# First input rows requested during constant set-up, row maxima in their own buffer, and pick rows loaded by two queues

## The edit

The constants' block gets a SyncE program, which issues the loads of the first 512 rows of `x` and of the first q weights; before, they were issued at the start of the projection's block. `row_max` is one buffer that lives through all attention phases, where before it was allocated in each core phase. In the cross core VectorE waits for the projection's stores only after its first 28 tiles of maxima. The eight copies of pick rows into the k stacks are issued by SyncE for half 0 and by ScalarE for half 1.

```diff
-def make_constants(nc, s, c):
+def make_constants(nc, s, c, first):
     ...
+        @block.sync
+        def _(sp):
+            load_first(sp, first)
 ...
-                    if not a.after:
-                        load_first(sp, a)
                     wait_for_core(sp, a)
 ...
-        row_max = sb("row_max", [P, 2, TT, HEADS_AT_ONCE])
+        row_max = a.row_max
 ...
-                def load_picks(sp):
+                def load_picks(engine, half):
 
-                    sp.wait_ge(s.picks_made, 1)
+                    engine.wait_ge(s.picks_made, 1)
                     picks = pick_rows[MAX_ROW:STACK_ROWS].bitcast(F32).rearrange("p (h f) n -> p f h n", f=HALVES)
                     for slot in range(STACK_SLOTS):
-                        for half in range(HALVES):
-                            r = half * HALF_ROWS
-                            sp.dma_start(k_stack[slot][r + PRODUCT_ROWS : r + ALL_ROWS].bitcast(F32), picks[:, half]).then_inc(s.picks_loaded, 16)
+                        r = half * HALF_ROWS
+                        engine.dma_start(k_stack[slot][r + PRODUCT_ROWS : r + ALL_ROWS].bitcast(F32), picks[:, half]).then_inc(s.picks_loaded, 16)
 ...
                     if cross:
-                        load_picks(sp)
+                        load_picks(sp, 0)
                     send_max(sp, 0)
 ...
                     if cross:
                         nc.scalar.activation(pick_rows[...], c.pick[...]...).then_inc(s.picks_made, 1)
+                        load_picks(act, 1)
 ...
-                    wait_for_projection(dve, a)
+                    if causal:
+                        wait_for_projection(dve, a)
                     for i in range(N16):
                         tile_max(0, i)
                     for i in range(a.lead):
                         tile_max(1, i)
+                    if cross:
+                        wait_for_projection(dve, a)
 ...
-        make_constants(nc, s, c)
         raw0 = sa("raw0", [P, KD * D])
+        row_max = sa("row_max", [P, 2, TT, HEADS_AT_ONCE])
 ...
-        layer = dict(scratch=scratch, body=4, carried=carried, xt0=xt0, raw0=raw0)
+        layer = dict(row_max=row_max, scratch=scratch, body=4, carried=carried, xt0=xt0, raw0=raw0)
 ...
+        make_constants(nc, s, c, first)
```

## The program it belongs to

```python
x = x + attn(_layernorm(x), w_qkv, w_out)                 # 16 heads of 32, causal
x = x + xattn(_layernorm(x), ctx, pos, pos, Wq, Wkv, Wout, bout)
x = x + ffn(x, ...)       # rms, q/k/v, rope, causal attention, router, 8 experts, shared MLP

def xattn(...):           # 32 heads of 16, not causal
    q = rope((x @ Wq)...); k, v = split(ctx @ Wkv); k = rope(k)
    w = softmax(einsum('bqhd,bkhd->bhqk', q, k) * scale)
    return einsum('bhqk,bkhd->bqhd', w, v).reshape(...) @ Wout + bout
```

## Where the time went without the edit

| | us |
|---|---|
| median of three runs | 2267.69 (2266.1 to 2270.49) |
| profiled execution, its own time | 2264.66 |
| profiled execution, span | 2262.8 |
| PE (TensorE) busy | 2050.2 (91%) |
| DVE (VectorE) busy | 1236.0 (55%) |
| ACT (ScalarE) busy | 880.9 (39%) |
| POOL (GpSimd) busy | 707.4 (31%) |

### One profiled run, no edit

One profiled execution on the slowest core, in us unless ns is written; L12 is line 12 of the kernel. 1 busy time (PEld: TensorE's weight loads), 2 busy tenths in 40 slices (PEclk: granted clock), 3 DMA queues, 4 the chain that ended last, 5 costly groups with the idle time before them and its releaser, 6 DMA issues. The chain is left out here.

```text
span 2262.8 us, 31473 instructions
## 1 busy us (share of the span) xinstructions
PE 2050.2 (91%) x10679; PEld 1371.7 (61%) x10679; DVE 1236.0 (55%) x2679; ACT 880.9 (39%) x1662; POOL 707.4 (31%) x610
## 2 busy tenths in 40 slices
PE   6998999877689999996987999969999988899998
PEld 5876666565433434334776666657888777565554
DVE  5546666477689798875876666534323242222221
ACT  3335544343368676773333544424222211011111
POOL 0004655256513232322554655501000000133332
PEclk9997999989789999997997999989999998999999
DMA  5457765355644546444457766461112053333332
GB/s 191 169 199 157 161 153 125 115 184 211 250 116 117 138 115 151 102 126 118 175 198 227 153 155 153 105 238 58 47 47 75 1 213 119 106 62 58 63 66 36
DMA packets 150514, 297.15 MB, mean 131 GB/s; under 512 B 24338, under 2 KB 42900, under 8 KB 149332
## 3 DMA queue, kind: packets, MB, share of 16 engines
q1 hardware_dynamic: 112772, 241.77, 36.6%
q10 hardware_dynamic: 28848, 34.74, 6.0%
q0 software_dynamic: 8736, 18.62, 4.5%
HBM read 181.55 MB, written 102.50 MB: 126 GB/s over the span
## 5 line engine op out<-in xcount | busy, mean ns | idle before, releaser
L1168 ACT ACTIVATE cross_c_prob<-bank 128x512 f32<-128x512 f32 x512 | 270.9, 598 | 117.9 <-PE bank L1007 116.8
L1207 DVE TENSOR_REDUCE cross_c_row_max<-bank 128x2 f32<-128x1024 f32 x256 | 300.0, 1212 | 29.3 <-PE bank L976 22.7
L1589 PE MATMUL bank<-moe_hT,moe_w 128*128 128x512 f32 x1056 | 259.8, 403 | 2.2 <-DVE moe_hT L1831 2.2
L1007 PE MATMUL bank<-stack 56*128 56x512 f32 (+4 forms) x768 | 234.4, 429 | 20.8 <-DMA stack<-rotary_c_max_rows 7.9
L976 PE MATMUL bank<-stack 48*128 48x512 f32 (+4 forms) x768 | 212.5, 457 | 37.2 <-PEq L70 19.7
L1589 PEld LDWEIGHTS bank<-moe_hT,moe_w 128*128 128x128 f32 x1056 | 205.4, 196 | 46.8 <-DVE moe_hT L1831 2.6
L1007 PEld LDWEIGHTS bank<-stack 56*128 56x128 f32 (+1 forms) x768 | 119.6, 193 | 151.3 <-ACT cross_c_prob L1168 70.0
L1677 PE MATMUL bank<-moe_w_e,moe_hT_e 128*128 x624 | 194.5, 465 | 2.3 <-DMA moe_w_e<-in_experts_packed 1.9
L976 PEld LDWEIGHTS bank<-stack 48*128 48x128 f32 (+1 forms) x768 | 104.6, 202 | 121.3 <-DVE cross_c_row_max L1207 53.3
L1203 DVE CUSTOM_DVE_ANT_0 first_c_masked<-bank,later 128x128 f32<-128x128 f32 (+3 forms) x256 | 115.8, 486 | 78.0 <-PE bank L976 77.0
L1677 PEld LDWEIGHTS bank<-moe_w_e,moe_hT_e 128*128 128x128 f32 x624 | 116.2, 191 | 64.3 <-issue 6.3
(11 more groups left out here) (344 smaller groups left out, 4037.8 us busy)
## 6 DMA issues: line engine op xcount, KB each, us to landing
moe_w_e<-in_experts_packed SPq DMA_DIRECT2D x8, 2176.0 KB, 9.0
qk_parts<-first_p_parts SPq DMA_DIRECT2D x32, 512.0 KB, 2.7
stack<-qk_parts SPq DMA_DIRECT2D x64, 256.0 KB, 6.8
qk_parts<-cross_p_parts SPq DMA_DIRECT2D x32, 512.0 KB, 2.7
stack<-qk_parts SPq DMA_DIRECT2D x256, 64.0 KB, 2.5
qk_parts<-rotary_p_parts SPq DMA_DIRECT2D x32, 512.0 KB, 2.7
moe_raw<-in_shared_packed SPq DMA_DIRECT2D x11, 768.0 KB, 11.0
stack<-qk_parts SPq DMA_DIRECT2D x16, 512.0 KB, 5.2
```

Source lines behind the costliest of these rows:

```text
L1007: last = nc.tensor.matmul(bank[:, 0 : S - q0], k_stack[slot][r : r + ALL_ROWS, at, m * P : (m + 1) * P], q_stack[slot][r : r + ALL_ROWS, a ...
L1168: nc.scalar.activation(probability(g, step // HEADS_AT_ONCE, step % HEADS_AT_ONCE), psum[bank_at["score", n]][:, 0 : S - q0], ACT.Exp).the ...
L1207: nc.vector.tensor_reduce(row_max[:, g % 2, m, j - 1 : j + 1], c.banks[:, first : first + WIDE, :], AX_X, ALU.max).then_inc(s.max_done, 1)
L1589: last = nc.tensor.matmul(psum[bank][:], weights(pa, f, k), hT[p % 2][:, pb, k, :], start=m == 0, stop=m == len(steps) - 1)
```

## On the chip

Change in run time: -0.27%.

The kernel after took 2259.65 us (median of 20 runs, 2249.73 to 2268.81) and the kernel before 2265.38 us (20 runs on the same chip, 2258.56 to 2273.51). The ratio is 0.9973 with a 95% interval of 0.996 to 0.9986: 3 to 9 us less. Forecast were 2261.7 us and a gain of 6.0 us.

A forecast was written before the change was run, and what follows sets the result against it. The prediction took both changed places as bound by latency, not by TensorE, with chains of first loads or first maxima. It summed 4.3 + 1.7 = 6.0 us, so 2267.7 - 6.0 = 2261.7 us, range 2258 to 2266.

The forecast's parts named there:

- The start, forecast at 4.3 us: Program start: SyncE can issue the first rows' load at about 0.89 us instead of 5.21, gaining 4.3 us.
- VectorE's wait for the projection's stores: Start of the cross core: without this wait VectorE's nine reductions, and so the max rows, start 1.9 us earlier.
- this start carries on to the first exponential and the end of the core: Cross core: TensorE and VectorE are full afterwards, so the 1.9 us earlier start lasts to its end, counted at 1.7 us.
- the 0.2 us for the loads: Cross core: delay by loads of values and weights in the same queues, lowering 1.9 us to the counted 1.7.
- four issues of pick rows instead of eight on SyncE make room: Cross core: eight issues hold SyncE until 620.83 us, four until 617.9, freeing it for max rows sent at 619.8.
- The sum, 6.0 us: Whole kernel: 4.3 us at the start plus 1.7 us in the cross core, from 2267.7 to 2261.7 us.

## Looking back

### Why the prediction was right in its sum and wrong in one term

The main cause of the gain is the early first load. Issued at 0.81 us of the program instead of 5.21, it moved the first statistics from 10.76 to 6.52 us and the first projection matmul from 21.91 to 17.67: 4.2 us. With the early load alone (and `row_max` in its own buffer) the kernel took 2259.61 us against 2268.57 (ratio 0.9953, 0.9934 to 0.9971). With everything else of the change but not the early load it took 2266.01 against 2268.57 (ratio 0.9984, 0.9966 to 1.0002), which can't be told from no change.

**The start, forecast at 4.3 us: right.** The step was that SyncE can issue the load when the other engines begin the constants' block, that the barrier at 5 us comes before the landing, and that nothing else holds the chain. The rows landed 4.24 us earlier (10.76 - 6.52) and the first matmul moved by the same 4.24. It lasted through the projection: ScalarE's load of the first core's output weights was issued at 171.1 to 171.8 us in the three traced kernels without the early load, and at 166.3 to 167.3 in the five with it.

**That VectorE's wait for the projection's stores was worth 1.9 us of its start in the cross core: nearly right.** VectorE began its maxima 0.83 us after TensorE's first score matmul and not 2.57, so 1.74 us earlier.

**That this start carries on to the first exponential and the end of the core, counted at 1.7 us: wrong.** TensorE's second pass, and with it the first exponential, needs the max rows, small transfers that are issued when the first maxima are done. The prediction said that they follow the maxima, and took off 0.2 us for loads in the same queues. From the first score matmul to the first exponential it measured 20.46 us after and 19.06 before: the maxima came 1.74 us earlier, and TensorE then waited 2.80 us for the max rows to land, where before it did not wait for them. The same kernel with ScalarE's loads of the output weights (1 MB) and the bias row put behind the fourth exponential had no such wait, and the interval measured 17.31 us, 1.75 less than before. Its time, 2262.3 us against 2268.55 (ratio 0.997), is that of the full change within the noise. So the mechanism holds where the transfers keep up, and the term that failed is the 0.2 us for the loads: they cost 3.15 us (20.46 - 17.31).

**That four issues of pick rows instead of eight on SyncE make room: right for the issue, wrong for what follows.** The issue time did halve (5.89 us for eight, 3.04 for four), and the max rows went out 12.41 us after the first score matmul instead of 13.35 with eight issues on SyncE and the maxima started early. But they landed later. With the maxima started early and all picks on SyncE the first exponential came after 18.32 us, with two queues after 20.55 (20.46 with the early load too).

The runs show two things that the delay needs. One stands in front of the max rows: without the output weights there, two queues gave 17.31 us, with the stack load still right behind. The other stands behind them: with the weights in front but the next stack's load held back until the max rows had landed, two queues gave 18.64 us (and a kernel of 2254.77 us against 2268.55). With all picks on SyncE both were there as well, and TensorE waited only 0.67 us: the max rows went out 0.94 us later and yet landed earlier. So the delay of the full change takes all three, the weights in front, the picks in two queues and the stack load behind. All picks on SyncE with the weights put later was not run, so whether the split gains anything then is open.

Stretches of 2 us, 16 and 18 us after the first score matmul, show how the transfers fare (their limits, length, busy time of PE, PEld, DVE, ACT and POOL, then granted clock, DMA share, GB/s). Before:

```profile
623.54:625.54 2.00, 1.33 (x6) 0.49 (x6) 2.00 (x3) 0.00 (x0) 0.00 (x0) 0.50 0.41 115
625.54:627.54 2.00, 1.73 (x6) 0.59 (x6) 2.00 (x3) 0.94 (x2) 0.00 (x0) 0.50 0.59 152
```

After:

```profile
616.33:618.33 2.00, 0.79 (x2) 0.29 (x2) 2.00 (x3) 0.00 (x0) 0.00 (x0) 0.50 0.75 133
618.33:620.33 2.00, 0.34 (x2) 0.37 (x4) 0.27 (x1) 0.00 (x0) 0.00 (x0) 0.50 0.99 131
```

With the output weights put behind the fourth exponential:

```profile
612.85:614.85 2.00, 1.93 (x6) 0.79 (x6) 2.00 (x3) 0.69 (x2) 0.00 (x0) 0.50 0.45 128
614.85:616.85 2.00, 1.65 (x5) 0.83 (x5) 2.00 (x3) 0.82 (x2) 0.00 (x0) 0.50 0.53 140
```

Before, the DMA engines were busy for 0.41 and 0.59 of the time and moved 115 and 152 GB/s; after, for 0.75 and 0.99, and moved only 133 and 131. About the same was moved by packets that took longer. From 616.33 us until the matmul at 619.99, only SyncE's queue moved anything (320 packets, 0.47 MB); ScalarE's, with the weights and its four picks, had emptied. So the late max rows were not waiting for ScalarE's picks at that time, and why SyncE's packets then took longer is not shown. The DMA view of the first 20 us of the cross core (KB each, median us from issue to landing) says the same of the stack's transfers. Before:

```profile
stack<-qk_parts SPq DMA_DIRECT2D x6, 64.0 KB, 2.4
```

After:

```profile
stack<-qk_parts SPq DMA_DIRECT2D x8, 64.0 KB, 4.2
```

With the output weights put behind the fourth exponential:

```profile
stack<-qk_parts SPq DMA_DIRECT2D x8, 64.0 KB, 2.3
```

It was 4.5 us in the kernel with two queues and no early load, 2.4 with all picks on SyncE, and 2.4 with two queues and the stack held back. The Trainium skill, page "DMA: Bandwidth & Descriptors", section "Issuing engines are not separate DMA queues", says that transfers issued by different engines end up on the same 16 DMA engines and interleave there, so that issuing on several saves only the sequencer's time. The trace agrees: 2.9 us of SyncE's issue time were saved (5.89 - 3.04) and the max rows landed no sooner; with the output weights in front they landed even later.

**The sum, 6.0 us: right, with its terms off.** The median moved by 5.7 us (ratio 0.9973, so 3 to 9 us). The start's 4.2 us lie inside. That 6.0 and 5.7 lie so close is luck: the 1.7 us of the cross core are in the forecast and not in the rows. What the cross core adds over its whole length is not resolved: from its first score matmul to its last exponential the trace shows 419.5 us before (1027.0 - 607.54) and 421.3 after, but 419.6 for the change without the early load (1022.8 - 603.23) and 422.8 for the early load alone (1018.2 - 595.44), whose cross core is the code of before.

What stays open: why the early load alone gained 9 us and the full change with the stack held back 13.8 us in their comparisons, where the rows account for 4.2 us at the start and 1.8 at the cross core. The record has two hints and no proof. The granted clock over the whole execution was higher in both: its median was 0.9475 with the early load alone and 0.9465 with the stack held back, against 0.945 for before in either comparison; whether the edits brought that or chance did, no run shows. And `row_max` in its own buffer was never run by itself. It is in every kernel here but the one before; the two that had it without the early load took 2.6 and 3.5 us less than before, each with an interval that reaches to no change. Against these two, on the same chip, the early load alone was 6.4 and 5.5 us faster (2266.01 and 2265.11 against 2259.61), nearer to its 4.2. Which shared part makes SyncE's packets take longer was not taken apart either.

### What to carry to other kernels

Issue the first loads in the program's first block, before any barrier, into buffers that nothing else uses: of 4.4 us of earlier issue, 4.2 reached the first matmul. Where a chain of small transfers is the last thing an engine waits for, look at what is in flight ahead of them and at what is sent right behind them before splitting their issues over two queues: here a 1 MB load ahead and a stack load behind cost more than the split saved, and moving either one gave time back (3.15 and 1.8 us to the first exponential). A wait that is removed is worth its length only up to the next wait: of the 1.74 us, 0.7 arrived with all picks on SyncE, because SyncE then sent the max rows 0.94 us later, and none arrived with two queues, because the max rows landed late.

### What the runs showed of the hardware that was not expected

The granted clock of TensorE comes back to its upper level at different times in executions of the same code. Two kernels have the cross core of the change, word for word: the full change and the one without the early load. Both wait 2.8 to 2.9 us for the first max rows. Stretches of 13 us, 17 and 30 us after the first score matmul, same columns as above. The full change:

```profile
617.33:630.33 13.00, 10.34 (x40) 4.65 (x44) 7.01 (x7) 6.00 (x12) 0.42 (x2) 0.50 0.33 50
630.33:643.33 13.00, 11.65 (x58) 3.77 (x50) 10.38 (x13) 8.20 (x16) 1.43 (x3) 0.76 0.24 66
```

Without the early load:

```profile
620.23:633.23 13.00, 10.25 (x48) 4.56 (x48) 8.04 (x8) 6.76 (x13) 0.42 (x2) 0.65 0.37 51
633.23:646.23 13.00, 11.30 (x72) 4.14 (x68) 11.68 (x14) 10.49 (x21) 3.03 (x5) 1.00 0.27 68
```

There the clock left 1.2 GHz (0.50) already in the first stretch and stood at 2.4 GHz (1.00) through the second; in the full change it stayed at 1.2 GHz through the first and was at both levels in the second (0.76). ScalarE's first copy of the output weights came 33.3 us after the first score matmul there (636.5), and 35.6 us in the first (635.9): 2.3 us of difference between two executions of the same instructions.

The clock also falls in the middle of busy phases, in some executions. In the first core, whose instructions none of these kernels changes, the stretches from 290 to 370 us before:

```profile
290.00:330.00 40.00, 38.06 (x282) 25.86 (x281) 25.91 (x98) 20.72 (x49) 22.02 (x16) 0.91 0.79 165
330.00:370.00 40.00, 38.45 (x272) 27.00 (x272) 24.26 (x90) 17.75 (x42) 21.93 (x15) 0.96 0.71 161
```

And with the early load alone, 4 us shifted:

```profile
286.00:326.00 40.00, 38.22 (x302) 26.63 (x301) 26.42 (x102) 20.91 (x51) 23.85 (x16) 1.00 0.82 175
326.00:366.00 40.00, 38.10 (x289) 26.80 (x292) 27.32 (x101) 20.45 (x47) 21.66 (x17) 1.00 0.77 169
```

PE was busy for as long but did 554 matmuls and not 591. The first fall follows a short wait that both executions have. Before, TensorE waited 1.01 us for the first core's max rows at 301 us and was busy for 2.99 us of the stretch from 298 to 302; the next two stretches of 4 us had a clock of 0.53 and 0.61. With the early load alone it waited 0.85 us at 296 and was busy for 3.15 us of the stretch from 294 to 298, and the clock stayed at 1.00. From first to last exponential the first core took 240.0 and 232.6 us. That scatter is several times the cross core's effects, so they can be read only from short intervals behind a common event and not from spans.
